# Layer norm on both sides of a windowed attention: normalised by parts inside the neighbouring stages

**Profile.** How to read it: one execution, slowest core, us unless ns; L and a number is a source line. 1 busy time by engine, 2 the same in 40 slices (tenths; PEclk the granted TensorE clock), 3 DMA queues, 4 the chain that set the end, 5 groups by cost and what they waited for, 6 DMA issues and landing times.

```text
span 1356.2 us, 55532 instructions
## 1 busy us (share of the span) xinstructions
PE 1146.9 (85%) x22892; PEld 942.8 (70%) x22892; DVE 1081.7 (80%) x3996; ACT 914.7 (67%) x2135; POOL 714.8 (53%) x645
## 2 busy tenths in 40 slices
PE   2755899976748899999998679999658999999996
PEld 1643666655727788888888347777437888888886
DVE  5955888857878889999994568888688899898981
ACT  3852666647657778887885436666557788888881
POOL 4234544414036778778785500000148787787882
PEclk9876999988969999999999979999769999999999
DMA  6000000000002222222222000000002222222223
GB/s 161 21 1 1 1 0 0 1 1 1 1 0 50 48 51 58 47 47 54 55 47 51 1 0 1 0 0 1 1 17 51 55 55 47 47 60 49 47 64 80
DMA packets 27557, 43.23 MB, mean 32 GB/s; under 512 B 6960, under 2 KB 18480, under 8 KB 27440
## 3 DMA queue, kind: packets, MB, share of 16 engines
q1 hardware_dynamic: 27440, 41.82, 13.8%
HBM read 6.15 MB, written 2.10 MB: 6 GB/s over the span
## 4 chain that ended last, share of the span: by engine, by line
PE 68%; DVE 10%; ACT 10%; issue 5%; POOL 3%; DMA 3%; SPq 2%; POOLq 0%; DVEq 0%; ACTq 0%
PE bank L1758 23%; PE bank L1769 7%; PE bank L1740 7%; ACT work L1072 5%; PE bank L1731 4%; PE bank L1466 2%; PE bank L1642 2%; PE bank L1479 2%; DMA rowsD<-work 2%; PE bank L1493 2%; PE bank L1624 2%; DVE work L902 2%; PE bank L1387 2%; PE bank L1363 2%; POOL work L345 2%
## 5 line engine op out<-in xcount | busy, mean ns | idle before, releaser
L1758 PEld LDWEIGHTS bank<-rowsD,work 128*32 128x32 f32 x16384 | 359.7, 195 | 62.4 <-issue 61.9
L1758 PE MATMUL bank<-rowsD,work 128*32 128x32 f32 x16384 | 370.7, 275 | 26.8 <-issue 17.8
L417 POOL TENSOR_SCALAR work<-work 128x1024 f32<-128x1024 f32 x64 | 181.6, 2837 | 129.2 <-ACT work L1235 129.0
L405 POOL TENSOR_TENSOR work<-work 128x512 f32<-128x512 f32 x128 | 167.8, 1334 | 28.5 <-ACT work L1260 27.3
L1235 ACT ACTIVATE work<-work 128x128 f32<-128x128 f32 x512 | 163.2, 413 | 1.9 <-DVE work L964 1.9
L1243 ACT ACTIVATE work<-work 128x128 f32<-128x128 f32 x512 | 158.1, 398 | 6.0 <-DVE work L974 6.0
L419 POOL TENSOR_TENSOR work<-work 128x1024 f32<-128x1024 f32 x64 | 152.4, 2381 | 5.3
L944 DVE STREAM_TRANSPOSE work<-work 128x1024 f32<-128x1024 f32 x128 | 151.2, 1220 | 1.8 <-ACT work L1243 1.8
L1260 ACT ACTIVATE work<-bank 128x512 f32<-128x512 f32 x128 | 77.6, 616 | 95.3 <-PE bank L1758 95.0
L1769 PE MATMUL bank<-kout,work 128*128 128x128 f32 x1024 | 128.1, 278 | 2.8 <-POOL work L405 2.8
L1740 PE MATMUL bank<-xT,kinT 128*128 (+1 forms) x512 | 126.2, 392 | 4.4 <-ACT work L1252 4.4
(11 more groups left out here) (193 smaller groups left out, 2306.0 us busy)
## 6 DMA issues: line engine op xcount, KB each, us to landing
rowsD<-work SPq DMA_DIRECT2D x256, 128.0 KB, 2.4
x_sb<-in_L_attn_x_dram SPq DMA_DIRECT2D x8, 256.0 KB, 4.5
out_dram<-x_sb SPq DMA_DIRECT2D x4, 512.0 KB, 5.3
headsel<-in_c_headsel_dram SPq DMA_DIRECT2D x1, 512.0 KB, 4.7
work<-in_L_ffn_key_in_dram SPq DMA_DIRECT2D x1, 512.0 KB, 8.3
kout<-in_L_ffn_key_out_dram SPq DMA_DIRECT2D x4, 128.0 KB, 5.3
work<-in_L_ffn_keys_dram SPq DMA_DIRECT2D x1, 256.0 KB, 2.9
wqkv<-in_L_attn_W_qkv_dram SPq DMA_DIRECT2D x1, 192.0 KB, 4.5
```

What stands on the lines that cost most here:

```text
L405: last = nc.gpsimd.tensor_tensor(cg[:, par, :].rearrange("p (j t) -> p j t", j=NCH)[:, :, half * 64:half * 64 + 64], csb[:, par, 512 * hal ...
L417: nc.gpsimd.tensor_scalar(wmask, both, 1.0 - 5e-7, None, ALU.is_ge).then_inc(s["wm"], 1)
L1758: last = nc.tensor.matmul(bank[2 + half][k * NK:(k + 1) * NK, :] .rearrange("p (j t c) -> p t c j", j=NCH, t=16)[:, t % 16, :, :], xrows[: ...
```

**Timings so far.**

| | us |
|---|---|
| median of 3 runs | 1356.14 (1355.06 to 1356.83) |
| the profiled execution's own time | 1358.1 |
| its span, first to last instruction | 1356.2 |
| first ffn ends, `l0`'s first projection starts | 82.03, 105.54 |
| last update of `l0`, first projection of the second ffn | 298.88, 311.36 |
| mean granted TensorE clock, share of full speed | 0.939 |

**Task.**

```
x = x + 0.5 * ffn0(layernorm(x))
x = x + attn0(layernorm(x))      # windows of 64 tokens, 16 heads of 8, q and k normed again
x = x + 0.5 * ffn0(layernorm(x))
x = x + 0.5 * ffn1(x)            # product keys: batch norm, top 8, 1024 experts
x = x + attn1(layernorm(x))
x = x + 0.5 * ffn1(x)
```

**Modification.** The work of `prep(1)` and `prep(2)` is taken apart and written into the stages beside them. `prep` is not called for k = 1 and 2. The statistics are finished in two parts: for k = 1 groups 0 to 3 and 4 to 7, for k = 2 groups 0 to 5 and 6 to 7 (`SPLIT`). For k = 0, 1 and 2 the square root and the reciprocal become ln, exp and one Newton step on DVE (`BY_LOG`). In the first ffn DVE runs `setup_rest` behind `update(1)`, combines the first part behind `update(3)`, normalises group 0 behind `update(4)` and group 1 behind `update(5)`; PE turns both before `project_out(6)`; ACT copies both between its relus of groups 6 and 7. The rest of stage 1 is written between the first steps of `l0`. At the end of `l0` groups 0 and 1 of stage 2 are normalised and turned before the last `weigh`, groups 2 to 7 within the second ffn. In groups 0 and 1 of stage 1 and all of stage 2 POOL normalises two tiles of four instead of one. POOL adds `b_proj` to one group after every second unit's copies, and `ffn_add` in the second ffn to one group behind each normalisation. PE's two `Fori` loops become straight code. `kM0`, `E0` and `PT0` alone now share memory with `h_ff`. "..." marks what is left out:

```diff
 
         NWF, NW = 14, 28
+
+        SPLIT = {1: 4, 2: 6}
+        BY_LOG = (0, 1, 2)
+
+        def parts(k, n):
+            return sum(2 if j in SPLIT else 1 for j in range(k)) + 1 + (k in SPLIT and n >= SPLIT[k])
+
+        def part_tiles(k, n):
+            split = SPLIT.get(k, NG)
+            return slice(0, split * GT) if n < split else slice(split * GT, NT)
+
+        def on_act(k, n):
...
-            def add_row(row, done):
-
...
+            def add_row(row, g, done):
+                xg = x_sb[:, g * GT:(g + 1) * GT, :]
+                nc.gpsimd.tensor_tensor(xg, xg, row[:, :].unsqueeze(1).to_broadcast([P, GT, D]),
+                                        ALU.add).then_inc(done, 1)
+
+            def ln_normalise(k, n):
+                s, base = pr, k * NG
+                pool.wait_ge(s["nr"], parts(k, n))
+                pool.wait_ge(s["tr"], base + n + 1)
+                for t in range(2, 3 if on_act(k, n) else 4):
+                    c = n * GT + t
+                    last = nc.gpsimd.tensor_scalar(xn[:, n % 2, t, :], x_sb[:, c, :], negmean[:, c:c + 1],
+                                                   rstd[:, c:c + 1], ALU.add, ALU.mult)
+                last.then_inc(s["xp"], 1)
...
                     if not (isinstance(u, int) and u < 2):
                         pool.wait_ge(s["qk"], u - 1)
+                    pool.wait_ge(pr["ev"], 2 + NG + u // 2 + 1)
                     nc.gpsimd.tensor_copy(xq0[:, par, :], xT[:, bass.ds(u * SEQ, SEQ)]).then_inc(s["xq"], 1)
...
-                for u in range(-2, 1):
+                for n in range(2, NG):
+                    ln_normalise(1, n)
+                pool.wait_ge(s_w, 16 * NW)
+                for u in range(-2, NP_):
                     sequence(u, u % 2)
+                    if u % 2 and u < NP_ - 1:
+                        add_row(bproj_bc, (u + 1) // 2, s["cb"])
...
+                if k == 1:
+                    ln_normalise(1, 0)
+                    ln_normalise(1, 1)
+                    head_keys_0(L0)
+                    continue
+                if k == 2:
+                    pool.wait_ge(s_set, SET_FFN)
+                    for n in range(NG + 2):
+                        if n < NG:
+                            ln_normalise(2, n)
+                        if n > 1:
+                            pool.wait_ge(pr["tr"], 2 + 2 * NG + n - 1)
+                            add_row(ffn_add, n - 2, ff["cb"])
+                    continue
...
-                    add_row(ffn_add, ff["cb"])
-                if k == 1:
-                    pool.wait_ge(s_w, 16 * NW)
-                    add_row(bproj_bc, L0["cb"])
-                    pool.wait_ge(s["ev"], 2 + (k + 1) * NG)
-                    head_keys_0(L0)
+                    for g in range(NG):
+                        add_row(ffn_add, g, ff["cb"])
...
+            def ln_finish(k, n):
+                s, q, c = pr, parts(k, n), part_tiles(k, n)
+                dve.wait_ge(s["sd"], q)
+                if k in BY_LOG:
+                    nc.vector.tensor_tensor(mdiff[:, c], stdev[:, c], stdev[:, c], ALU.mult).then_inc(s["nw"], 1)
+                    dve.wait_ge(s["nw"], 3 * q - 2)
+                    nc.vector.tensor_tensor(mdiff[:, c], mdiff[:, c], vareps[:, c], ALU.mult).then_inc(s["nw"], 1)
+                    dve.wait_ge(s["nw"], 3 * q - 1)
+                    nc.vector.tensor_scalar(mdiff[:, c], mdiff[:, c], -0.5, 1.5, ALU.mult, ALU.add).then_inc(s["nw"], 1)
+                    dve.wait_ge(s["nw"], 3 * q)
+                    nc.vector.tensor_tensor(rstd[:, c], mdiff[:, c], stdev[:, c], ALU.mult).then_inc(s["rstd"], 1)
+                else:
+                    nc.vector.reciprocal(rstd[:, c], stdev[:, c]).then_inc(s["rstd"], 1)
+                dve.wait_ge(s["rstd"], q)
+                dve.wait_ge(s["nm"], q)
+                nc.vector.tensor_tensor(shift[:, c], negmean[:, c], rstd[:, c], ALU.mult).then_inc(s["nr"], 1)
...
+                if f == 1:
+                    ln_normalise(2, 2)
+                    ln_normalise(2, 3)
                 sums(0, 0)
...
+                for g in range(NG - 2):
+                    sums(g + 1, (g + 1) % 2)
+                    if f == 1:
+                        if g == 1:
+                            ln_finish(2, SPLIT[2])
+                        if g + 4 < NG:
+                            ln_normalise(2, g + 4)
+                    ffn_update(f, g)
+                    if f == 0:
+                        if g == 1:
+                            setup_rest()
+                        if g == 3:
+                            ln_aggregate(1, 0)
+                        if g == 4:
+                            ln_finish(1, 0)
+                            ln_normalise(1, 0)
+                        if g == 5:
+                            ln_normalise(1, 1)
+                    if f == 1 and g < 4:
+                        keep_weights(g)
                 sums(NG - 1, 1)
-                update(NG - 2, 0)
-                update(NG - 1, 1)
+                ffn_update(f, NG - 2)
+                if f == 1:
+                    ffn_update(f, NG - 1)
...
-                for u in range(-2, 1):
+                ln_normalise(1, 2)
+                ln_normalise(1, 3)
+                spread(0)
+                ffn_update(0, NG - 1)
+                ln_aggregate(1, SPLIT[1])
+                scale(0)
+                ln_finish(1, SPLIT[1])
+                for n in range(4, NG):
+                    ln_normalise(1, n)
+                for u in range(-1, NP_ - 2):
...
+                ln_aggregate(2, 0)
+                sequence(NP_ - 2, 0)
+                ln_finish(2, 0)
+                sequence(NP_ - 1, 1)
+                ln_normalise(2, 0)
+                ln_normalise(2, 1)
+                sequence(NP_, 0)
+                ln_aggregate(2, SPLIT[2])
...
+            def ln_root(k, n):
+                s, q, c = pr, parts(k, n), part_tiles(k, n)
+                act.wait_ge(s["ve"], q)
+                if k in BY_LOG:
+                    nc.scalar.activation(mdiff[:, c], vareps[:, c], ACT.Ln).then_inc(s["ln"], 1)
+                    act.wait_ge(s["ln"], q)
+                    nc.scalar.activation(stdev[:, c], mdiff[:, c], ACT.Exp, scale=-0.5).then_inc(s["sd"], 1)
+                else:
+                    nc.scalar.activation(stdev[:, c], vareps[:, c], ACT.Sqrt).then_inc(s["sd"], 1)
...
+                at = n % 2 if k == 2 and n < 2 else 6 + n % 2
+                nc.scalar.activation(xT[:, n * GW:(n + 1) * GW], bank[at][:, :], ACT.Copy).then_inc(s["ev"], 1)
...
+                    if f == 0 and g == 5:
+                        ln_root(1, 0)
+                    if f == 0 and g == 6:
+                        ln_evacuate(1, 0)
+                        ln_evacuate(1, 1)
+                    if f == 1 and g + 2 < NG:
+                        ln_evacuate(2, g + 2)
+                        if g == 0:
+                            ln_root(2, SPLIT[2])
...
-                nc.scalar.preload_act_table_set("natural_log_exp_and_others")
+                squares(0)
+                ln_normalise(1, 2)
+                ln_normalise(1, 3)
+                roots(0)
+                ln_evacuate(1, 2)
+                ln_evacuate(1, 3)
+                ln_root(1, SPLIT[1])
+                keys(0)
+                queries(0, 0)
+                ln_normalise(1, 4)
+                ln_normalise(1, 5)
+                for n in range(4, NG):
+                    ln_evacuate(1, n)
+                    if n + 2 < NG:
+                        ln_normalise(1, n + 2)
+                for u in range(-1, NP_ - 1):
+                ln_root(2, 0)
+                sequence(NP_ - 1, 1)
+                ln_evacuate(2, 0)
+                ln_evacuate(2, 1)
+                sequence(NP_, 0)
...
+            nc.scalar.preload_act_table_set("natural_log_exp_and_others")
...
+            def ln_turn(k, n):
+                s, base = pr, k * NG
+                pe.wait_ge(s["xn"], base + n + 1)
+                pe.wait_ge(s["xp"], base + n + 1)
+                pe.wait_ge(s["xa"], act_tiles(k, n))
+                pe.wait_ge(s["ev"], base + n + 1)
+                if k == 2 and n == 0:
+                    pe.wait_ge(L0["sub"], 4 * NP_ + 4)
+                at = n % 2 if k == 2 and n < 2 else 6 + n % 2
+                for t in range(GT):
+                    last = nc.tensor.transpose(bank[at][:, t * P:(t + 1) * P], xn[:, n % 2, t, :], ident[:, :])
+                last.then_inc(s["tr"], 1)
...
+                if f == 0:
+                    project_in(0, 0)
+                    project_in(0, 1)
+                else:
+                    ln_turn(2, 2)
+                    ln_turn(2, 3)
                 project_out(0, 0)
...
+                for g in range(2, NG):
+                    project_in(f, g)
+                    if f == 0 and g == NG - 1:
+                        ln_turn(1, 0)
+                        ln_turn(1, 1)
+                    if f == 1:
```

(20 more changed lines are left out.)

229 lines of the change are left out of this document (85 added, 144 removed).

**Effect.** The kernel now needs 0.52% less time.

| | before | after |
|---|---|---|
| median, us | 1356.76 (1354.96 to 1359.13, 11 runs) | 1348.92 (1345.67 to 1353.99, 11 runs) |
| ratio, 95% interval | | 0.9948 [0.9933, 0.9962] |
| profiled execution, span | 1358.1, 1356.2 | 1348.92, 1347.1 |

Faster by 7.8 us in the medians, where 6.2 were predicted. The two traces are compared by five stretches that follow each other: the first relu; from there to `masked(0)` (seam 1); from `masked(0)` to the last masked copy (the loop of `l0`); from there to `update(15)` (its tail); from there to the last update of the second ffn; and the rest, which the change does not touch.

A forecast was written before the change was run, and what follows sets the result against it. The prediction saw two seams around l0 where engines wait, up to some 40 us open, with ACT and DVE full in the first ffn. Terms 0.9 - 8.8 + 4.9 - 3.2 = -6.2 gave 1349.9 us, range 1339 to 1357.

The forecast's parts named there:

- Stage 0 (+0.9): Stage 0's layer norm: ln, exp and a Newton step cost 0.9 us (0.5 to 1.2), all on the path.
- First seam (-8.8): Between first ffn and l0: masked(0) starts at 104.0 instead of 112.81, 8.8 us won (-13 to -5).
- The new wait: End of first ffn: PE, ACT and DVE wait on normalise(1, 1) behind update(5); ACT ends at 86.7, 8.6 us lost.
- Bias row in the loop (+4.9): Loop of l0: POOL's row adds delay DVE's L639; seven adds at 0.7 us cost 4.9.
- 0 if L639 gets in first: Loop of l0: lower bound of the row adds' cost, 0 if DVE's L639 runs before POOL's add; upper bound 9.8.
- Edits at nothing: Sqrt table load before prep(3), PE's straight code instead of loops, and new memory places: no cost or gain.
- Second seam (-3.2): Between l0 and second ffn: first update 7.3 us earlier, DVE's added 4.1 leaves the ffn's end 3.2 earlier (-9 to +2).
- two turns and two projections: Tail of l0: PE's added 3.1 us around weigh(15, 1), some 0.3 overlapping; update(15) at 304.4, +5.5.
- rival B: First ffn: after its pause PE runs project_out(6) and the next at the lower rate, 5.2 us more, 1355.1; chance 0.15.
- A (room after all): L639 slips in before POOL's adds and DVE's extra 4.1 in the second ffn hide; about 1341; chance 0.25.
- C (POOL blocks DVE one for one): Second ffn: POOL's 18.2 us of tiles and adds block DVE's sums fully, 13.9 more, 1363.8; chance 0.08.
- The collision: DVE and POOL sharing an SBUF lock: trace judged milder than the rule; sums(6) loses 1.2, by the rule 2.1.

The follow-up runs named there:

- norm_early: Changed kernel with DVE's normalisation of group 1 of stage 1 moved from behind update(5) to ahead of sums(6); 1340.61 us, 0.9881 of the kernel before.
- adds_behind: Changed kernel with row adds inside l0 waiting on POOL for the scale of the unit three ahead; 1342.36 us, 0.9895 of the kernel before.
- three_edits_no_fill: Changed kernel with group 1 normalised before sums(6), row adds behind the scale three units ahead, and l0's tail re-ordered; 1332.28 us, 0.9809 of the kernel before.
- turns_early: Changed kernel, l0's tail re-ordered: stage 2 groups 0 and 1 turned before weigh(15, 0), outputs(15) before the second projection; 1339.07 us, 0.9869 of the kernel before.
- pe_filled: Changed kernel with six matmuls that nobody reads added to PE in the tail of l0; 1344.44 us, 0.9911 of the kernel before.
- the first seam alone: Changed kernel with stage 2 put back to prep(2), one burst of row adds and the old order; 1347.93 and 1350.01 us, 0.9936 and 0.9943 of the kernel before.
- adds_late: Changed kernel with row adds in l0 waiting for the scale two units ahead, already met when reached; 1346.73 us, 0.9926 of the kernel before.

**Why the prediction was right, point by point.**

The total was right (1349.9 predicted, 1348.92 measured), and so were most of its terms, but not all: two errors of about 5 and 3 in the second seam and smaller ones elsewhere partly cancel. Up to the last update of the second ffn the traces give -5.1, and the prediction -6.2; where the medians get the other 2.7 of their 7.8 was not found. So that the total came within 1.0 is in part luck.

*Stage 0 (+0.9).* +0.76 at the first relu. Right.

*First seam (-8.8).* The new wait was where the prediction put it: ACT's relus end at 86.55 (86.7 predicted), `l0`'s first projection comes at 90.28 (90.6), `masked(0)` at 103.22 (104.0). The measured times hold the 0.8 of stage 0 and the predicted ones do not, so the fit is less close than it looks: together with stage 0 it is -9.6 against -7.9. About 0.7 of the difference is the collision in `sums(6)`, put at 1.2: from its first operation to the update behind it took 4.30, that of `sums(5)` 3.84. The gap of ACT was 4.60, a little under the sign of 5 or more. norm_early shows the cause that was named, DVE's second normalisation behind `update(5)`, to be worth 3.3.

*Bias row in the loop (+4.9).* The mechanism is shown by adds_behind, and its size: 0.67 for each of the six long periods, 4.4 together with the slow start of the loop. The prediction's bound of "0 if L639 gets in first" was the wrong picture of what can be done: POOL's order decides who gets in first, and it costs one wait.

*Edits at nothing.* The loop without any adds is 1.1 longer than before (162.32 against 161.20; 10.77 a period against 10.61 to 10.70). The step "PE's straight code in place of loops ... nothing either way" is so far off by 1.1. Whether it is the straight code, POOL's added wait or the places in memory was not tried.

*Second seam (-3.2).* -1.1, with both halves mis-sized. The step that failed is "two turns and two projections, 3.1, before and behind `weigh(15, 1)`, of which some 0.3 overlaps. So update(15) comes at 304.4 (+5.5)". The tail grew by 10.3. Of this, 2.0 come ahead of `turn_outputs(14)` (18.13 against 16.11): 0.7 is PE's wait for DVE, where the finish was put in, and some 1.3 a longer stretch at the half clock, which three_edits_no_fill does not have (16.85). The other 8.3 come behind it. The 3.1 took durations at the full clock. At half of it seven pieces take 4.9 more than at the full one (as the kernel before and turns_early have them): 0.8 `weigh(15, 1)`, 0.3 `weigh(15, 0)`, 0.5 `outputs(14)`, 0.5 and 0.2 the last two turnings of the attention, 0.8 the turns of groups 0 and 1, 1.8 the projections. The 3.4 that are left are, even with the 0.7, less than the 5.5 that the prediction gave the moved work. The prediction knew the price of PE's lower rate, used it in rival B, and looked for it only in the first ffn; in the tail it counted PE's added work and did not ask for the clock at which it would run. pe_filled and turns_early show it. The other half came out better: from `update(15)` to the first update it took 13.9 where the prediction has 16.2, with 3.0 in `sums(0)` for POOL's work; four L651 took 4.15 instead of 3.32, so it cost 0.8. From the first to the last update 42.9, 3.7 more than before (4.1 predicted). Counted from the last masked copy, the first update came 4.7 earlier than before (7.3 predicted) and the last 1.1. The wait of ACT that the prediction read at 321.34 is not one: the relus of the kernel before ran on to 323.33, and 321.34 is where its chain leaves ACT; no term rests on it.

*The rivals.* A (room after all): L699 did not slip in, and the second ffn grew by 3.7 from its first to its last update. B (PE at the lower rate in the first ffn): only the first six matmuls of `project_out(6)` took 1.49 instead of 0.83; the mechanism was right, the place wrong. C (POOL blocks DVE one for one): three of the second ffn's first four sums grew by 0.8 each and the others not at all, 2.5 instead of 18; beside the first sums POOL's pieces mostly came while an operation of DVE was running, and then POOL's got longer.

*The collision.* L699 ends 0.09 after the add. Of the four L651 of `sums(0)` three keep their 0.75, and the one that starts while the add runs ends 0.56 after it. The lock of the Trainium skill, "SBUF — State Buffer", section "SBUF: two separate sides", by which the one that comes second blocks until the first is done, fits both; it stops whichever comes second, so not every collision is at DVE's cost, as rival C took it. The prediction called the trace milder because L595 grew by 0.82 and not by the 1.23 of a whole add; but an operation that comes during an add loses only what is left of it, so that comparison does not speak against the rule.

**What to carry to other kernels.**

When work is moved into a stretch where engines wait for each other, ask what PE does in the pause ahead of it: the turns of stage 2 placed in the pause cost the tail nothing and the clock stayed at 1.00, placed behind it they ran at half the clock. Such a stretch can fall without the moved work too, as it did with the first seam alone. Where a GpSimd instruction only has to be done "some time", give it a wait that puts it behind the VectorE instructions of the critical circle. And put the last result that others wait for ahead of work that can wait, as `outputs(15)` ahead of the second projection.

**What was not expected of the hardware.**

- Adding 5.6 us of matmuls to PE in the tail of `l0` made what follows `turn_outputs(14)` 3.5 shorter, because the granted clock stayed at 1.00 instead of 0.50.
- The same schedule (changed, adds_late) gave medians of 1348.92 and 1346.73, and the executions of one kernel lie up to 8 apart, with the granted clock of light stretches different from one to the next.
- An add of POOL and the sums of DVE do not slow each other evenly. The add that comes while a sum's operation runs takes 1.69 or 1.78 instead of 1.27, and then the one operation that comes during the add takes 1.57 instead of 0.75; the others of the four keep 0.75.
